# Graph layer with f32 node rows: added by VectorE, folded in two column groups

### What does this kernel compute?

```python
x0 = layernorm(x)
msg = relu(x0[src] + edge_attr @ W_e + b_e)           # 21250 x 512
aggr = segment_sum(msg, dst, num_segments=1250)
h = (1 + eps) * x0 + aggr
h = silu(bn(h @ W1 + b1)); x = x + silu(bn(h @ W2 + b2))
x = x + experts(layernorm(x))                          # top-k routing, 16 experts
```

### What was edited?

Node rows are stored, gathered and added in f32. VectorE adds the gathered row (times 8) to the edge product in the bank; ScalarE writes the relu once, in f32. The fold now has the one-hot (f32, 64 columns) as its stationary, and 256 columns of the message as the moving side, once for each of two column groups; the step's sum is then copied by ScalarE and turned back by two transposes on TensorE. The bias goes into the edge product through two more rows of the weights, and the product with the low weights takes 66 rows of a second copy of the transposed edges. In the start, the f16 halves of the table fall away, node columns are split between ScalarE and VectorE, and loads and small steps change their order.

```diff
-        node_rows = nc.dram_tensor("node_rows", (N, 2 * H), F16).ap()
+        node_rows = nc.dram_tensor("node_rows", (N, H), F32).ap()
-        onehot = [edge_take(P, J * WIN // 2).bitcast(F16)...
+        edge_hi_T = [edge_take(ED + 2, J * 64).bitcast(F16)...
+        onehot = [edge_take(P, J * WIN)...
 # SyncE: the edges' second load and the small vectors now follow the node rows
-                sp.wait_ge(tab_lo, (g + 1) * XG)
+                sp.wait_ge(xn_ready, (g + 1) * XG)
 # GpSimd
+            pool.memset(msg[:, J:2 * J, :], 0.0).then_inc(hot_clear, 1)
-                    pool.wait_ge(msg_ps, w * (SB * J) + (CREDIT + (i - ago + 1) * J))
+                    pool.wait_ge(row_used, w * (SB * J) + (CREDIT + (i - ago + 1) * J))
 # ScalarE, start and steps
-                    act.wait_ge(xn_ready, t + 1)
-                    act.activation(tabs[:, t, 0, :], xn[:, t, :], ACT.Copy).then_inc(tab_hi, 1)
+            def edge_columns(b):
+                act.activation(edge_T[b][:, :, 0:P], turned[:, :, 0:P], ACT.Copy)
+                act.activation(edge_hi_T[b][0:ED, :, 0:P], turned[0:ED, :, 0:P], ACT.Copy).then_inc(edge_cp, 1)
+            def sum_copy(n, b):
+                act.wait_ge(folded, n * J + J)
+                act.wait_ge(sum_turned, n + 1)
+                act.activation(fold_sum[:], bank[6 + b][:, 0:H // 2], ACT.Copy, scale=1.0 / E_SCALE).then_inc(sum_out, 1)
             def step(w, g, b, place):
+                sum_copy(n, b)
                 ...
-                    act.activation(msg[:, b * J + j, 0, :], bank[j][0:P, :],
-                                   ACT.Relu).then_inc(msg_hi, 1)
+                    act.activation(msg[:, b * J + j, :], bank[j][0:P, :], ACT.Relu).then_inc(msg_ready, 1)
 # VectorE, start and steps
-                    dve.tensor_tensor(tabs[:, t, 1, :], xn[:, t, :], tabs[:, t, 0, :], ALU.subtract).then_inc(tab_lo, 1)
-                    dve.wait_ge(msg_hi, n * J + j + 1)
-                    dve.scalar_tensor_tensor(out=msg[:, b * J + j, 1, :],
-                                             in0=bank[j][0:P, :], scalar=0.0,
-                                             in1=msg[:, b * J + j, 0, :], op0=ALU.max,
-                                             op1=ALU.subtract).then_inc(msg_lo, 1)
+                    dve.wait_ge(edge_ps, n * J + j + 1)
+                    dve.wait_ge(row_in[r][part(j)], rows_landed(w, g, r, place, j))
+                    dve.scalar_tensor_tensor(out=bank[j][0:P, :], in0=row(r, j), scalar=E_SCALE,
+                                             in1=bank[j][0:P, :], op0=ALU.mult, op1=ALU.add).then_inc(row_used, 1)
-                    if j == 1:
+                    if j == 2:
+                        dve.wait_ge(sum_turned, n + 2)
                         dve.wait_ge(acc_done, n + 1)
                         accumulate(n, b).then_inc(acc_done, 1)
 # TensorE
             def fold(j, b):
-                for p in range(2):
-                    for k in range(HK):
-                        last = pe.matmul(bank[6 + b][:, k * WIN:(k + 1) * WIN],
-                                         msg[:, b * J + j, p, k * 128:(k + 1) * 128], onehot[b][:, j, :],
+                for a in range(2):
+                    last = pe.matmul(bank[6 + b][a * WIN:(a + 1) * WIN, 0:H // 2], onehot[b][:, j, :],
+                                     msg[:, b * J + j, a * (H // 2):(a + 1) * (H // 2)],
                 ...
+            def turn_sum(n, b):
+                pe.wait_ge(sum_out, n + 1)
+                for k in range(HK // 2):
+                    last = pe.transpose(bank[6 + b][:, k * 128:(k + 1) * 128], fold_sum[:, k * 128:(k + 1) * 128],
+                                        ident[:])
+                last.then_inc(sum_turned, 1)
             def edge_product(j, b):
                 pe.matmul(bank[j][0:P, :], edge_T[b][:, j, 0:P], We_hi[:], start=True, stop=False,
                           skip_group_check=True)
-                return pe.matmul(bank[j][0:P, :], edge_T[b][:, j, 0:P], We_lo[:], start=False, stop=False,
-                                 skip_group_check=True)
+                pe.matmul(bank[j][0:P, :], edge_hi_T[b][:, j, 0:P], We_lo[0:ED + 2, :], start=False, stop=True,
+                          skip_group_check=True).then_inc(edge_ps, 1)
             def step(w, g, b, place):
                 for j in range(J):
-                    pe.wait_ge(msg_lo, n * J + j + 1)
+                    pe.wait_ge(msg_ready, n * J + j + 1)
                     edge_product(j, b)
-                    pe.wait_ge(row_in[r][part(j)], rows_landed(w, g, r, place, j))
-                    for p in range(2):
-                        last = pe.matmul(bank[j][0:P, :], ident_scaled[0:P + 1, 0:P], row(r, j)[:, p, :],
-                                         start=False, stop=(p == 1), skip_group_check=True)
-                    last.then_inc(msg_ps, 1)
                     if j == 0:
                         pe.wait_ge(acc_done, n + 1)
                     fold(j, 1 - b)
                     if j == 0:
                         edge_transposes(n + 1, 1 - b)
+                    if j == 1:
+                        turn_sum(n, b)
```

More of the change, by code:

```diff
@@ L125, in gnn_ffn_kernel @@
         edge_T = [edge_take(128, J * 64).bitcast(F16).rearrange("p (j c) -> p j c", j=J) for _ in range(2)]
-        onehot = [edge_take(P, J * WIN // 2).bitcast(F16).rearrange("p (j c) -> p j c", j=J) for _ in range(2)]
+        edge_hi_T = [edge_take(ED + 2, J * 64).bitcast(F16).rearrange("p (j c) -> p j c", j=J) for _ in range(2)]
+        onehot = [edge_take(P, J * WIN).rearrange("p (j c) -> p j c", j=J) for _ in range(2)]
         rel = [edge_take(P, J) for _ in range(2)]
@@ L208, in gnn_ffn_kernel @@
         half = 2 * J * H
-        rows = big[0:P + 1, 0:half].bitcast(F16).rearrange("p (s w h) -> p s w h", w=2, h=H)
-        late_rows = [pair16[i][0:P + 1].rearrange("p w a (s h) -> p (w a s) h", h=H)
-                     .rearrange("p (s w) h -> p s w h", w=2) for i in range(2)]
+        rows = big[0:P, 0:half].rearrange("p (s h) -> p s h", h=H)
+        late_rows = [pair16[i][0:P].rearrange("p w a h -> p (w a h)").bitcast(F32)
+                     .rearrange("p (s h) -> p s h", h=H) for i in range(2)]
         def row(r, j):
-            return rows[:, r * J + j, :, :] if r < 2 else late_rows[r - 2][:, j, :, :]
-        msg = big[0:P, half:2 * half].bitcast(F16).rearrange("p (s w h) -> p s w h", w=2, h=H)
-        tabs = msg
+            return rows[:, r * J + j, :] if r < 2 else late_rows[r - 2][:, j, :]
+        msg = big[0:P, half:2 * half].rearrange("p (s h) -> p s h", h=H)
         z1T = big[:, 0:F1 * N].rearrange("p (f n) -> p f n", f=F1)
@@ L253, in gnn_ffn_kernel @@
         W2_16 = pair16[1][:].rearrange("p w a (k f) -> p w (a k) f", f=H)
-        be = pair16[0][0:1, 1, 0, 2 * H:4 * H].bitcast(F32)
-        be16 = pair16[0][0:1, 1, 1, 0:2 * H].rearrange("p (w h) -> p w h", w=2)
+        bias_rows = slice(ED, ED + 2)
+        be = pair16[0][bias_rows, 1, 0, 2 * H:4 * H].bitcast(F32)
+        be_high = pair16[0][bias_rows, 1, 1, 0:H]
+        be_scaled = pair16[0][bias_rows, 1, 1, H:3 * H].bitcast(F32)
         ends = [pair16[i][0:SB, 0, 0, :].bitcast(I32)[:, 0:P * J] for i in range(2)]
@@ L331, in load_edges @@
                                  ).then_inc(edge_in[i % RING], 16)
+            for half_rows in (slice(0, ED), slice(ED, 2 * ED)):
+                sp.dma_start(We32[half_rows, :], W_e).then_inc(params_in, 16)
             load_edges(0)
-            load_edges(1)
-            for g in range(NT // XG):
-                sp.wait_ge(tab_lo, (g + 1) * XG)
[L338 to L347, removed]
+            sp.dma_start(eps1[:], eps.partition_broadcast(128)).then_inc(params_in, 16)
+            sp.dma_start(be[:], b_e.partition_broadcast(2)).then_inc(params_in, 16)
+            for g in range(NT // XG):
+                sp.wait_ge(xn_ready, (g + 1) * XG)
+                for r0, r1 in SPRAY:
+                    sp.dma_start(by_tile(node_rows)[r0:r1, g * XG:(g + 1) * XG, :],
+                                 xn[r0:r1, g * XG:(g + 1) * XG, :]).then_inc(tab_out, 16)
+            load_edges(1)
+            o = 0
+            for v, k in ((b1, F1), (g1, F1), (beta1, F1), (b2, HK), (g2, HK), (beta2, HK)):
+                sp.dma_start(vecA[o:o + k, :], v.rearrange("(k p) -> k p", p=128)).then_inc(vec_in, 16)
+                o += k
+            sp.dma_start(vecB[0:EX * HK, :], fb1.rearrange("e (k p) -> (e k) p", p=128)).then_inc(vec_in, 16)
+            sp.dma_start(vecB[EX * HK:, :], fb2.rearrange("e (k p) -> (e k) p", p=128)).then_inc(vec_in, 16)
+            sp.dma_start(gate_s[:], gate_t).then_inc(gate_in, 16)
             sp.wait_ge(pass_ready, 1)
@@ L440, in _ @@
                     ago = RING if i >= SB % RING else SB % RING
-                    pool.wait_ge(msg_ps, w * (SB * J) + (CREDIT + (i - ago + 1) * J))
```

(141 more changed lines are left out.)

77 lines of the change are left out of this document (31 added, 46 removed).

### What does the profiler show before the change?

How to read it: one execution, slowest core, us unless ns; L and a number is a source line. 1 busy time by engine, 2 the same in 40 slices (tenths; PEclk the granted TensorE clock), 3 DMA queues, 4 the chain that set the end, 5 groups by cost and what they waited for, 6 DMA issues and landing times.

```text
span 706.8 us, 13074 instructions
## 1 busy us (share of the span) xinstructions
PE 560.0 (79%) x4701; PEld 419.8 (59%) x4701; DVE 369.8 (52%) x950; ACT 286.8 (41%) x556; POOL 292.1 (41%) x247
## 2 busy tenths in 40 slices
PE   2387788888779888888999996650379999999991
PEld 2254455555446564555555554540279999999991
DVE  7644546556565674667736953968732332332110
ACT  3943435444544454457527613440013333333331
POOL 1078787777777777720000000000042544544431
PEclk9988989999999998999999998675569999999996
DMA  8479797968686878830632003690028899854322
GB/s 194 148 183 207 187 209 183 210 182 204 176 207 189 193 193 194 202 103 1 238 120 98 22 1 120 203 324 1 0 72 254 249 253 265 259 133 65 55 27 28
DMA packets 75284, 108.80 MB, mean 154 GB/s; under 512 B 32139, under 2 KB 36803, under 8 KB 75246
## 3 DMA queue, kind: packets, MB, share of 16 engines
q0 software_dynamic: 43712, 53.95, 32.8%
q1 hardware_dynamic: 30364, 53.80, 25.2%
q10 hardware_dynamic: 1170, 0.55, 0.4%
HBM read 95.25 MB, written 12.79 MB: 153 GB/s over the span
## 4 chain that ended last, share of the span: by engine, by line
PE 71%; issue 9%; DVE 8%; ACT 4%; DMA 3%; POOL 2%; DVEq 0%; ACTq 0%; POOLq 0%; SPq 0%; another core or an unknown queue 0%
PE bank L1231 12%; PE bank L1212 11%; PE bank L1388 10%; PE bank L1401 10%; PE bank L1190 6%; PE bank L1197 6%; PE bank L1199 5%; PE bank L1247 3%; PE bank L1414 2%; PE bank L1173 2%; POOL big L444 1%; PE bank L1378 1%; DMA pair<-node_rows,edge_home 1%; PE bank L1369 1%; ACT big L571 1%
## 5 line engine op out<-in xcount | busy, mean ns | idle before, releaser
L884 DVE SCALAR_TENSOR_TENSOR big<-bank,big 125x512 f16<-125x512 f32 x170 | 116.3, 688 | 108.2 <-ACT big L571 74.8
L571 ACT ACTIVATE big<-bank 125x512 f16<-125x512 f32 x170 | 99.3, 597 | 130.4 <-PE bank L1212 97.3
L454 POOL DMA_INDIRECT big<-token_rows,idx x32 | 32.5, 1015 | 279.0 <-DVE idx L1097 268.5
L444 POOL DMA_INDIRECT big<-node_rows,edge_home x90 | 110.0, 1222 | 62.4 <-issue 54.8
L444 POOL DMA_INDIRECT pair<-node_rows,edge_home x80 | 98.6, 1232 | 30.7 <-issue 20.7
L1190 PEld LDWEIGHTS bank<-edge_home,big 125*128 125x128 f16 x1400 | 70.0, 100 | 58.1 <-issue 27.1
L1190 PE MATMUL bank<-edge_home,big 125*128 125x64 f16 x1400 | 80.1, 196 | 16.3 <-issue 14.0
L1197 PE MATMUL bank<-edge_home 128*125 128x512 f16 x170 | 73.2, 431 | 4.7 <-issue 3.3
L1199 PE MATMUL bank<-edge_home 128*125 128x512 f16 x170 | 69.1, 406 | 1.7 <-issue 1.6
L463 POOL DMA_INDIRECT out<-rows_z,idx x32 | 47.9, 1497 | 32.2 <-ACT rows_z L689 23.6
L1212 PE MATMUL bank<-big,ident_scaled 126*125 126x512 f16 x180 | 56.2, 393 | 1.7 <-DMA big<-node_rows,edge_home 1.4
(11 more groups left out here) (215 smaller groups left out, 975.7 us busy)
## 6 DMA issues: line engine op xcount, KB each, us to landing
raw<-in_L_ffn_w SPq DMA_DIRECT2D x12, 1024.0 KB, 6.2
pair<-in_L_ffn_w SPq DMA_DIRECT2D x8, 1024.0 KB, 6.0
pair<-in_edge_attr SPq DMA_DIRECT2D x36, 140.0 KB
raw<-in_L_gnn_W SPq DMA_DIRECT2D x16, 256.0 KB
edge_home<-in_L_ffn_w SPq DMA_DIRECT2D x4, 1024.0 KB, 8.2
xs_home<-in_L_ffn_w SPq DMA_DIRECT2D x4, 1024.0 KB, 7.1
aggT<-in_L_ffn_w SPq DMA_DIRECT2D x4, 1024.0 KB, 7.5
xs_home<-in_x SPq DMA_DIRECT2D x5, 448.0 KB
```

Source lines behind the costliest of these rows:

```text
L444: pool.indirect_dma_start(row(i % RING, j)[0:P].rearrange("p w h -> p (w h)"), None, node_rows, bass.IndirectOffsetOnAxis(src_i[:, i, j:j ...
L454: pool.indirect_dma_start(xg[e % XR][:, a, :], None, token_rows, bass.IndirectOffsetOnAxis(idx[:, e, a:a + 1], 0)).then_inc(xg_in[e % XR], 16)
L571: act.activation(msg[:, b * J + j, 0, :], bank[j][0:P, :], ACT.Relu).then_inc(msg_hi, 1)
L884: dve.scalar_tensor_tensor(out=msg[:, b * J + j, 1, :], in0=bank[j][0:P, :], scalar=0.0, in1=msg[:, b * J + j, 0, :], op0=ALU.max, op1=ALU ...
```

### How long did it take before?

| | |
|---|---|
| time, median of 3 runs | 708.44 us (706.46 to 710.69) |
| profiled execution: its time / its span | 708.62 us / 706.8 us |
| mean granted TensorE clock | 0.91 |
| busy: PE / DVE / ACT / POOL | 560.0 / 369.8 / 286.8 / 292.1 us |
| gathers (L444): first / last start | 34.2 / 304.3 us |
| folds (L1190): first / last start | 42.6 / 327.5 us |
| VectorE low half (L884) | 170 x 688 ns |
| ScalarE relu (L571) | 170 x 597 ns |
| f32 expert products (L1388) | 512 records of 156 columns, 10% of the chain that ended last |

### Faster or slower?

New time over old: 0.9662, so faster.

The changed kernel takes 685.2 us, median of nine runs (680.9 to 695.8), against 708.11 us before. The 695.8 us is a run in a slower state, and the ratio, 0.9662 with a 95% interval of 0.9637 to 0.9687, is taken without it. The profiled execution took 682.7 us and spans 680.9 us, 25.9 us less than the span before.

The account below looks back on a forecast made before the run. GpSimd's gathers were to bound the edge stage; 8 us at the start, about 6 of waiting and 7 of backlog took 708 us to 687 us, 8 times in 10 between 668 and 709.

Parts of the forecast that it names:

- The gathers as the bound after the change: Edge stage: 170 unchanged gathers on GpSimd, one every 1.5 us at best, 34 steps in 257 us or more.
- The start: Before the first gather: f16 halves leave the chain, some 6 us, with the reordered start 8 us.
- TensorE then needs about 5 or 7.3 us a step: Edge steps, with the sum's transposes: f32 folding costs 0.45 us if column groups overlap, 0.9 if not.
- the relief: Edge blocks: 0.43 us of row products leaves TensorE, and f32 folding replaces 0.23 us of f16 folding.
- GpSimd's waiting and the backlog: Edge stage: about 6 of GpSimd's 13 us waiting for unreleased rows saved, and 7 of TensorE's backlog after the last gather.
- The forecast's way to slower: Edge steps: TensorE needs 7.3 us plus 2.5 us of stalls, giving about 745 us; chance of slower 0.16.

### Why the time came out near the forecast, and which steps missed

The forecast said that GpSimd's gathers would bound the stage after the change, that an earlier start, GpSimd's waiting and TensorE's backlog would together give 21 us, and so 687 us. The time is 685.2 us, the profiled span 25.9 us shorter.

- **The gathers as the bound after the change: right.** From first to last gather 260.0 us, the pure pace being about 256; GpSimd waits 0.6 us for released rows. When the first gather was held back by 7.3 us and nothing else touched, the kernel took 692.9 instead of 685.2 us.
- **The start: right in mechanism, 8 us forecast, 7.3 measured.** The f16 halves left ScalarE's and VectorE's chain.
- **"TensorE then needs about 5 or 7.3 us a step", against 5.9 before, as the reason why it would keep up: this step failed.** The shortest steps take 6.26 us. The column groups do overlap (0.47 us a block where folds follow one another), but each block pays about 0.25 us for going to column groups and back, which the sum had left out. TensorE has more to do per step than before, and is as busy over the span (563 against 560 us), yet it keeps up.
- **What holds in its place is the number of TensorE's products, the main cause that the runs show.** The kernel before sent 65 matmuls a step, the changed one 37 (each f32 fold product counted as the two records that the trace shows). Before, neighbouring fold products that wait for nothing were torn apart in 47 places (starts over 0.2 us apart instead of 0.03), 23.8 us in all; after, in none. In the kernel before, with each block's eight fold products of 64 columns made four of 128 (the same columns; the low halves of the messages left out of the sums), the time fell from 709.2 to 699.1 us on one chip and from 694.3 to 684.4 us on another. On the second the stage then ran at the gathers' pace with all row products in place; on the first this gave back, by the traces, 8.0 of the 10.1 us that the change won between the gathers and only 0.5 of the 11.9 us behind them. On a third chip, with the low half of the next edges formed earlier in both kernels, the wide folds took the time from 692.6 to 685.8 us and the stretch behind the gathers from 18.8 to 9.8 us. In the changed kernel, with each edge product cut into four, the same columns and 67 matmuls a step, the time rose to 718.0 us, more than the kernel before; the gathers took 280.0 instead of 260.0 us, and the last fold came 25.0 instead of 11.3 us after the last gather. The row products' columns, which the forecast took for the relief, gave 9 us when they were left out altogether, though they are 73 us of work: the gaps stayed and the mean granted clock of the stage fell from 0.93 to 0.79. Leaving them out also takes 10 matmuls a step away.
- **GpSimd's waiting and the backlog: mis-sized.** Forecast 6 and 7 us, measured 10.1 (the gathers' span) and 11.9 (last gather to last fold): TensorE caught up almost entirely, not by half. The forecast gave no reason for these sizes but the relief of TensorE that did not come, so that they came out on the right side is partly luck.
- **What is given back at the end was not in the sum: 3.4 us.** After the last fold the sum is copied and turned before VectorE can add it, so that the next layer starts 4.1 instead of 2.3 us later, and its first part takes 19.5 instead of 18.5 us, at a mean granted clock of 0.86 instead of 0.91. This hid part of the mis-sizing, so the total came closer than its terms.
- **The forecast's way to slower, column groups one after the other, did not happen:** 20 records of 256 columns took 2.4 us, where one after another they would take 4.5.

What stays open: on the chip of the first runs, the old kernel with wide folds (699.1 us) is still 6 us behind the changed kernel with its rows held back to the same start (692.9 us). In its trace TensorE stands 51.6 us ahead of the edge transposes, waiting for VectorE's low half, which the changed order of engines all but removes (4.2 us). That this wait is the 6 us was not shown: wide folds and an early low half together were run on other chips only, and on the one where wide folds alone were run too, the wait was small without it (1.6 us) and the early low half gave nothing. So on the chip of the first runs no run wins, in the old kernel, what the change won behind the gathers. Each product brings its own weight load, so no run tells whether the number of products or that of weight loads counts. Open is also what makes the gaps: they wait for no semaphore that the trace shows, and loads of instructions are too few for them (4 packets on their queues between 65 and 313 us, for 47 places). The gaps are also not the whole price of small products: with the edge products cut in four they were 7.9 us of 33. Nor is it known why one chip runs the kernel before 13 us faster than another while the changed kernel differs by 2 us (685.2 and 683.1). On the faster chip the whole change is worth 1.4%.

### What carries over to other kernels?

Count TensorE's products, not only its columns: where many products of 64 columns run beside a loop of other engines, half as many of twice the width can be worth as much (10 us here) as leaving out over a third of the columns (9 us). Before taking work off an engine, look whether its bursts are torn by gaps that wait for nothing; work taken away can come back as waiting and half clock. And once an engine that can't be sped up bounds a stage, what pays in full is starting it earlier (7.3 us earlier, 7.7 us here), while what is added behind its end is given back (3.4 us here).

### What did the hardware show that had not been expected?

- Two f32 products of 256 columns in two column groups start 7 ns apart and overlap: 0.47 us for both with their two passes; a block takes 0.25 us more where full-width products lie between.
- Starts of neighbouring fold products 0.2 to 0.7 us apart instead of 0.03, without a wait, in groups about every third step, with eight small products a block; none with four products of twice the width.
- Cutting a block's two edge products of 512 columns into pieces of 128 costs 0.03 us a block on the array (6.42 against 6.26 us a step) and 33 us in the loop.
